# Three multiplications of the identity with the bias table, between the own and the halo part of the depthwise convolution

### Which function is being tuned?

```python
x_n = _ln_c(x)                                    # (4, 96, 256, 256)
V  = einsum('oc,bchw->bohw', Wv, x_n) + bv
QK = einsum('oc,bchw->bohw', Wqk, x_n) + bqk
...                                               # rolled by 4, windows of 8x8, 3 heads of 32
attn = softmax(q * SCALE @ k.T + bias + MASK)
out  = attn @ v
Vp   = pad(V, 2, 'reflect')
conv = depthwise(Vp, Wdw 5x5, groups=96) + bdw
x = x + Wp @ (conv + out) + bp
...                                               # then layer norm and feed-forward, added to x
```

### Which lines change?

After the sixth own group and before the first halo group of every band, TensorE waits for the store of the first Q and K, since the new products go to the PSUM bank that held Q. Then it multiplies the identity with 1152 columns of the bias table (512, 512 and 128). Nothing reads the products.

```diff
                 pe.wait_ge(s_mats, 16 * 2 * C // PIECE)
                 for g in range(OPEN):
                     from_own(g)
+                pe.wait_ge(s_qk0_e, 1)
+                stay_busy(2, 1152)
                 for g in range(0, GROUPS, 2):
                     for k in (g, g + 1):
                         from_halo(k)
```

### What does the profiler show before the change?

How to read it: one execution, slowest core, us unless ns; L and a number is a source line. 1 busy time by engine, 2 the same in 40 slices (tenths; PEclk the granted TensorE clock), 3 DMA queues, 4 the chain that set the end, 5 groups by cost and what they waited for, 6 DMA issues and landing times. The chain is left out here.

```text
span 878.3 us, 34938 instructions; the slowest of 8 cores (873.0 to 878.3 us)
## 1 busy us (share of the span) xinstructions
PE 784.1 (89%) x14053; PEld 600.7 (68%) x14053; DVE 653.9 (74%) x2434; ACT 609.7 (69%) x1265; POOL 576.0 (66%) x535
## 2 busy tenths in 40 slices
PE   6677999999988999999988899999988788899984
PEld 4456967777765867777756867777766686676762
DVE  4572578998993579998994379989899164788885
ACT  3564089999876079999876058999968207898973
POOL 3231047999995047999995036999998203799997
PEclk9768999999999999999999999999999999999999
DMA  6791332122212421122212421122222331111111
GB/s 167 223 295 54 106 93 65 51 63 65 75 55 71 124 83 56 56 75 65 71 51 68 135 83 56 51 62 75 65 66 72 116 97 29 29 39 44 51 56 55
DMA packets 42849, 70.60 MB, mean 80 GB/s; under 512 B 7360, under 2 KB 38472, under 8 KB 42688
## 3 DMA queue, kind: packets, MB, share of 16 engines
q1 hardware_dynamic: 40449, 61.26, 22.9%
q10 hardware_dynamic: 2240, 7.11, 2.5%
HBM read 41.55 MB, written 12.58 MB: 62 GB/s over the span
## 5 line engine op out<-in xcount | busy, mean ns | idle before, releaser
L750 ACT ACTIVATE kept<-ps 64x256 f32<-64x256 f32 (+3 forms) x384 | 187.9, 489 | 150.2 <-PE ps L698 108.5
L750 ACT ACTIVATE area<-ps 128x384 f32<-128x384 f32 (+4 forms) x450 | 220.8, 552 | 73.0 <-PE ps L740 19.8
L1124 POOL TENSOR_TENSOR small<-small,power 128x4 f32<-128x4 f32 (+4 forms) x98 | 133.8, 1366 | 54.9 <-DVE small L922 48.6
L1160 POOL TENSOR_TENSOR area<-area 128x768 f32<-128x768 f32 x64 | 94.1, 1470 | 61.5 <-DVE area L1051 61.5
L1044 DVE TENSOR_TENSOR area<-ps,table 128x384 f32<-128x384 f32 x144 | 66.3, 505 | 54.5 <-PE ps L544 54.5
L1185 POOL CAST area<-area 128x1548 fp8e5<-128x1548 f16 x64 | 95.3, 1489 | 7.3 <-DVE area L1108 7.3
L1010 DVE COPY v_own<-ps 128x408 f32<-128x408 f32 (+1 forms) x64 | 37.8, 608 | 78.2 <-PE ps L586 76.1
L459 PE MATMUL ps<-wv_s,win 97*64 97x96 f32 x1428 | 83.7, 265 | 11.5 <-ACT win L750 11.4
L1166 POOL TENSOR_TENSOR area<-area,v_own 128x384 f32<-128x384 f32 x64 | 76.4, 1194 | 25.0 <-DVE area L1075 24.6
L653 PEld LDWEIGHTS ps<-kept,area 128*64 128x64 f32 x1536 | 65.4, 136 | 36.1 <-issue 31.8
L459 PEld LDWEIGHTS ps<-wv_s,win 97*64 97x64 f32 x1428 | 69.3, 147 | 29.1 <-issue 17.8
(11 more groups left out here) (87 smaller groups left out, 1658.1 us busy)
## 6 DMA issues: line engine op xcount, KB each, us to landing
kept<-in_xr SPq DMA_DIRECT2D x93, 192.0 KB, 2.7
area<-in_xw SPq DMA_DIRECT2D x64, 192.0 KB, 2.5
out<-area SPq DMA_DIRECT2D x64, 192.0 KB, 1.9
conv_own<-in_own SPq DMA_DIRECT2D x16, 384.0 KB, 6.4
area<-v_own SPq DMA_DIRECT2D x40, 102.0 KB
area<-v_own ACTq DMA_DIRECT2D x40, 102.0 KB
conv_halo<-in_halo SPq DMA_DIRECT2D x16, 192.0 KB, 7.1
area<-v_own ACTq DMA_DIRECT2D x60, 25.5 KB
```

What stands on the lines that cost most here:

```text
L750: return nc.scalar.activation(o, i, ACT.Copy, scale=scale)
L1124: gp.tensor_tensor(small[:, k, 2, lo:hi], small[:, k, 1, lo:hi], power[:, lo:hi], ALU.pow).then_inc(s_rl, 1)
L1160: gp.tensor_tensor(pp, pp, rowmax.unsqueeze(2).broadcast_to([128, 12, 64]), ALU.subtract).then_inc(s_sub, 1)
```

### What were the times without the change?

| | |
|---|---|
| time, median of 3 runs | 882.32 us (882.24 to 882.35) |
| the profiled execution's own time | 880.14 us |
| its span, slowest core (core 6) | 878.3 us |
| spans of cores 0 and 4 | 877.7 us, 877.6 us |
| spans of the other five cores | 873.0 to 875.7 us |
| TensorE / VectorE / ScalarE / GpSimd busy on core 6 | 89% / 74% / 69% / 66% |
| mean granted TensorE clock of core 6, as a share of full speed | 0.975 |
| 48 own or halo matmul records (two groups) at full clock | 1.64 us in bands 1 to 3, 1.98 us in band 4 |
| first halo groups of core 6 start at | 85.55, 286.32, 485.86 and 695.52 us |
| the store of the first Q and K on core 6 begins its last piece at | 84.60, 283.98, 483.48 and 694.85 us |
| fill of 384 columns (`stay_busy`) at the end of the same stage | 0.91 us |
| idle of TensorE before the sixth own group of bands 2 and 3, core 6 | 0.63 and 0.71 us |

### What did the forecast say?

TensorE was taken to set the convolution stage's pace. On core 6, +3.2 us of delay less 1.6 of saved clock gave about +1.6; the slowest core, about +0.9, hence 883.2 us, range 880.4 to 885.6.

### What happened to the run time?

The kernel needs nearly the same time, 0.29% more.

The changed kernel takes 885.28 us (median of 22 runs) beside 882.28 us for the kernel before (22 runs). The ratio is 1.0029, with a 95% interval of 1.0015 to 1.0042: it is slower by about 2.6 us (0.0029 x 882.3). The runs in which a die ran at a lower clock (three of the changed kernel's 22, 911.75 to 935.43 us) are in the medians and left out of the ratio. The profiled execution took 882.18 us, which is the fastest of the 22, so its trace shows less of the loss than the median run had: the spans of cores 0, 2, 4 and 6 average 879.1 us in it and 880.4 us over the 19 runs that the ratio counts. Those 19 spread from 882.18 to 888.05 us; each kernel has one trace, so what sets them apart was not seen.

What follows compares the result with a forecast made beforehand.

Steps and rivals of the forecast that it cites:

- the fill can start only when ScalarE has stored the first Q and K: Convolution stage, core 6: store ends at 85.37 us in band 1, halo starts at 85.55; band 3 leaves 1.61 us.
- 1152 columns take about 2.2 us and hold back what follows by 2.15 from the store's end: Before the halo groups on core 6: they start 1.97 us later in band 1, about 0.6 and 0.5 in bands 2 and 3.
- in band 4 a delay of some 1.9 us is swallowed by the later wait: Convolution stage of band 4: a later wait of 1.61 us swallows the fill's delay of some 1.9 nearly whole.
- in band 1 the clock falls as it did and in band 3 it stays up: Core 6: idle stays 2.6 us in band 1; in band 3 it drops from 2.49 to about 0.9, saving one clock loss.
- core 6 pays 3.2 us and gets 1.6 back, +1.6: Core 6, all four bands: delays add about 3.1 to 3.3 us, one saved clock loss returns 1.6, about +1.6 net.
- the slowest core moves by less, +0.9: Whole kernel: the slowest core moves by less than core 6's +1.6 us, about +0.9.
- The allowance for cores that had lost more clock before: Cores that lost clock more often before the change were to gain more from the fill than core 6.
- The way to the other side: Fill keeps the clock up in all bands of every slow core: 880.0 us; faster by over 0.2% had chance 0.18.
- the stage waits once and then runs without gaps: Convolution stage: TensorE waits once, for the DMAs bringing chunk 0's neighbour values, then runs without gaps to the stage's end.

### Why was the prediction right in direction and too small in size?

The main cause of the measured +0.29% is that the fill of 1152 columns, 2.2 us at full clock and 3.1 to 3.9 where the clock fell, stands in front of the halo groups from the moment ScalarE's store of the first Q and K ends, and not in the idle time ahead of it. On cores 0, 2, 4 and 6, which end last, it moved the first halo groups by 6.3 us a core over the four bands, and the rest of the stages gave back 5.3: 4.4 of clock and 0.9 of waits for later copies. With the wait for the store alone, without columns, the kernel took 882.45 us beside 882.69; with twice the columns 898.04; with the columns in bands 1 and 4 only 886.47 beside 881.78. The profiled stages explain 1.0 us, or 1.2 when the stages of several kernels are pooled by band, of the 2.6 us in the ratio; the profiled execution was the fastest of its kernel, and how the rest is shared out in the slower ones was not seen.

The forecast was 883.2 us, +0.9, with 880.4 to 885.6 as its range. The measured 885.28 lies just inside the upper end. The largest chance, 0.49, stood on a change within 0.2%; the ratio says 0.29% slower, to which 0.33 was given. Point by point:

- That the fill can start only when ScalarE has stored the first Q and K: right. It started 0.05 us after the store (82.72 us on core 6, first band). The cause of the late store is visible ahead of it: ScalarE first issues the copies of chunk 0, 6.37 us for seven of them on core 6 before.
- That 1152 columns take about 2.2 us and hold back what follows by 2.15 from the store's end: right at full clock (2.21 us, next group 2.14 later), mis-sized where the clock is low. Five of the 32 fills took 3.13 to 3.90 us. The delays were put at about 5.0 us on core 6 before what later waits swallow (1.97, 0.6, 0.5 and 1.9 in the four bands). They measured 7.56: from the K products to the first halo group, summed over the bands, it was 33.01 us before and 40.57 after. Two fills at low clock hold 1.66 + 1.69 = 3.35 of that. The other 4.2 us are less than forecast, since in band 1 the store did not end where it had before: the seven issues ahead of it took 5.50 us in place of 6.37, and the delay was 1.14 us in place of 1.97.
- That in band 4 a delay of some 1.9 us is swallowed by the later wait: the step that missed most. The waits inside the stage went from 1.87 to 0, as said, but the fill took 3.90 us and the halo groups started 3.58 us later in the stage, so band 4 of core 6 grew from 35.65 to 37.06 us. On cores 0, 2, 4 and 6 it was 1.07 us longer in the mean.
- That in band 1 the clock falls as it did and in band 3 it stays up: the other way round on core 6. In band 1 the idle stretch was 1.78 us and not the 2.6 forecast, since the store ended sooner; the fill and all behind it ran at full clock, and the stage was 0.40 us shorter. In band 3 the fill ran at a granted 0.55 after an idle stretch of only 0.93 us, and took back the 1.6 us that the rest of the stage had gained. Over the four cores the forecast was true of band 3 three times in four, and in band 1 it was wrong three times in four. One row does not allow a forecast for one core and band: the kernel with the wait alone lost the clock on core 6 in the first band after 3.49 us of idle, while the kernel before, after 2.77 us, ran the first two halo groups nearly at full speed (1.79 us) and only the two own groups after them slowly (2.99 us). The Trainium skill says in "TensorE: Matmul & The Clock Gate", in its Part 1 on the clock gate, that the window which the hardware watches runs freely, so that the same kernel shows more or fewer slow matmuls from run to run. These traces agree: in band 3 the same fill ran slowly on core 6 in the changed kernel (3.87 us) and on core 4 in the kernel with columns in bands 2 and 3 only (3.90 us), and on the other three of these cores took 2.21 us both times.
- That core 6 pays 3.2 us and gets 1.6 back, +1.6: its stages grew by 2.33 us (123.63 to 125.96). The terms were 7.56 us of delay against 5.0 forecast, 3.56 of clock won behind the fills against 1.58, and 1.67 of vanished waits against some 1.8. Since 3.35 of the delay is low clock inside the fills, what the clock gave back in all was 0.2 us and not 1.6: the slow stretches moved into the fills. This is the term that made the sum too small. That the sum still came within 0.7 us is luck: the delay at full clock was 0.8 us smaller than forecast.
- That the slowest core moves by less, +0.9: failed. The ratio says +2.6 us, the medians +3.0. The allowance for cores that had lost more clock before was not borne out: core 0, which in the trace of before had lost the most (some 6.1 us), had the longest stages after but for core 6 (125.94 us, 1.1 more than before), and its own first fill took 3.90 us.
- The way to the other side, a clock kept up in all bands of these cores, was mis-priced too. With the same columns ahead of the sixth own group the clock did stay up nearly everywhere, and the kernel was not faster (ratio 1.0017, 0.9999 to 1.0034): of 4.4 us a core won, 3.0 turned into waits for the copies of later chunks, and 1.2 into later first halo groups. That the stage waits once and then runs without gaps, which the forecast started from, nearly held before in bands 1 to 3 (0.2 us of later waits a core) and not in band 4 (1.05 us); with the columns ahead of the sixth own group these waits were 0.2, 0.8, 1.3 and 1.9 us in the four bands.

The same page of the Trainium skill says under "HAM oscillation — how this bites in real kernels" that a wait for a DMA can drop the clock and that the next work then starts cold. The trace agrees: in band 3 of core 6 before, after a wait of 2.49 us for a DMA, 48 records took 2.65 us where 1.64 is the full-clock time.

### What carries over to other kernels?

Before work is put in to keep TensorE's clock up, look at what the fill itself has to wait for: one that starts when the real work could nearly start is a delay, and it can be the fill that then runs at the low clock. Price the gift by the next thing that would stop the engine, here the copies of the next chunk, and not by the time lost at low clock. And where the clock falls on one core and not on the next in the same code, compare stage sums over several cores and runs, since one core's band can come out either way.

### What was not expected of the hardware?

- In band 3 of the changed kernel TensorE idled for 0.72 to 0.75 us, multiplied for 0.93 us and idled for 0.93 us ahead of the fill on each of cores 0, 2, 4 and 6; the fill ran slowly on one of them (3.87 us) and at full clock on three (2.21 us). Behind an idle stretch of 2.77 us the fill of core 2 in band 4 took 3.13 us and the two groups after it 2.67, where 1.98 is the full-clock time, so the clock fell only in the middle of the fill:

```profile
694.54 3.13 PE L554 MATMUL ps<-table,ident_s 128*128 128x512 f32 x6 [2.77 <-ACT kept L752]
697.60 2.67 PE L586 MATMUL ps<-area,conv_halo 64*64 64x85 f32 x48
```

- The copies of chunk 1 do not land at a fixed time. With the columns ahead of the sixth own group, TensorE waited for them until 15.85 us after the start of the K products (core 4, band 3: 475.72 to 491.57); in the changed kernel the same pair of groups started after 15.2 us and did not wait. Both kernels issue these copies in the same order. Why they landed at least 0.6 us sooner was not settled.
- ScalarE's issues of the same seven copies do not take a fixed time: in band 3 5.16 to 5.17 us on cores 0, 2, 4 and 6 before and 4.61 to 4.65 on the others, in band 1 5.51 to 6.99 and 4.74 to 4.75. With 2304 columns they took 6.39 us in band 3 of core 0, and the sixth own group, which waits for a store of ScalarE behind them, waited 1.95 us, where it waited 0.75 us with 1152. No run tells why the issues took longer.
